# Graph aggregation: 64 instead of 57 dense count blocks in the two later aggregations, 14 of them built late

**Trace summary.** One profiled execution on the slowest core, in us unless ns is written; L12 is line 12 of the kernel. 1 busy time (PEld: TensorE's weight loads), 2 busy tenths in 40 slices (PEclk: granted clock), 3 DMA queues, 4 the chain that ended last, 5 costly groups with the idle time before them and its releaser, 6 DMA issues.

```text
span 4926.4 us, 70338 instructions
## 1 busy us (share of the span) xinstructions
PE 3633.7 (74%) x24900; PEld 2923.6 (59%) x24900; DVE 2478.8 (50%) x7221; ACT 1992.1 (40%) x3896; POOL 2878.0 (58%) x2841
## 2 busy tenths in 40 slices
PE   0067677787788778777777777877887777777777
PEld 0045444455455445555677777777776777777777
DVE  4587556665566656565344344534433333333333
ACT  1423344444454444444344344534543333333333
POOL 7226545555545555553566666666646666666665
PEclk9978889998999989999888888888988888788888
DMA  5252333333333334335554555555575555555554
GB/s 161 61 126 82 91 103 113 109 115 112 117 118 112 115 115 128 115 118 181 192 165 158 178 177 170 160 182 179 168 235 180 183 170 183 168 183 184 171 181 141
DMA packets 380662, 726.70 MB, mean 148 GB/s; under 512 B 71170, under 2 KB 288359, under 8 KB 359327
## 3 DMA queue, kind: packets, MB, share of 16 engines
q0 software_dynamic: 130960, 325.58, 23.1%
q1 hardware_dynamic: 191270, 361.69, 21.4%
q10 hardware_dynamic: 58080, 34.88, 2.4%
HBM read 559.52 MB, written 163.30 MB: 147 GB/s over the span
## 4 chain that ended last, share of the span: by engine, by line
PE 61%; another core or an unknown queue 14%; issue 8%; DVE 8%; ACT 6%; DMA 1%; POOL 1%; ACTq 0%; DVEq 0%; POOLq 0%
PE ps L1684 43%; PE ps L1648 8%; PE ps L1589 7%; ACT cast_r L1352 3%; ACT arena L1236 2%; DVE arena L1981 2%; DVE arena L1976 2%; PE ps L1624 2%; DVE cast_r L2159 1%; DMA table<-arena 1%; POOL arena L1426 1%; PE ps L1602 0%; PE ps L1614 0%; DVE S_r L1998 0%
## 5 line engine op out<-in xcount | busy, mean ns | idle before, releaser
L1451 POOL DMA_INDIRECT ring_r<-parts,arena x1636 | 1666.1, 1018 | 939.1 <-issue 452.5
L1684 PE MATMUL ps<-Xr,cast_r 128*128 128x256 f32 (+1 forms) x11172 | 1802.1, 315 | 529.1 <-ACT cast_r L1352 230.0
L1684 PEld LDWEIGHTS ps<-Xr,cast_r 128*128 128x128 f32 x11172 | 1628.2, 215 | 618.0 <-issue 289.1
L1451 POOL DMA_INDIRECT arena<-parts,arena x984 | 1040.9, 1058 | 824.0 <-PE ps L1589 533.8
L1352 ACT ACTIVATE cast_r<-arena 128x896 fp32r<-128x896 fp8e3 x912 | 849.0, 949 | 1443.5 <-PE ps L1684 947.1
L1648 PE MATMUL ps<-arena 128*128 128x196 bf16 (+1 forms) x5102 | 1088.3, 248 | 437.2 <-issue 215.7
L1236 ACT ACTIVATE arena<-ps 128x392 fp8e3<-128x392 f32 x1824 | 876.8, 499 | 1215.7 <-PE ps L1648 822.6
L1684 PE MATMUL ps<-arena 128*128 128x388 bf16 x4900 | 1236.1, 348 | 39.7 <-DVEq L2055 30.5
L2159 DVE CAST cast_r<-arena 128x896 fp32r<-128x896 fp8e3 x684 | 439.2, 645 | 1430.6 <-PE ps L1684 857.3
L1648 PEld LDWEIGHTS ps<-arena 128*128 128x128 bf16 x5102 | 495.6, 104 | 756.6 <-issue 331.8
L1976 DVE TENSOR_TENSOR arena<-arena 128x384 bf16<-128x384 bf16 (+4 forms) x1394 | 511.2, 398 | 659.0 <-PE ps L1648 475.7
(11 more groups left out here) (187 smaller groups left out, 1695.3 us busy)
## 6 DMA issues: line engine op xcount, KB each, us to landing
arena<-counts SPq DMA_DIRECT2D x103, 1568.0 KB
counts<-arena SPq DMA_DIRECT2D x57, 1568.0 KB
ring_r<-parts,arena POOLq DMA_INDIRECT x1636
Xr<-parts SPq DMA_DIRECT2D x28, 896.0 KB, 12.2
arena<-table SPq DMA_DIRECT2D x294, 64.0 KB
arena<-parts,arena POOLq DMA_INDIRECT x984
parts<-arena ACTq DMA_DIRECT2D x110, 128.0 KB
parts<-arena SPq DMA_DIRECT2D x86, 128.0 KB
```

The lines of the kernel that those rows point to most:

```text
L1451: pool.indirect_dma_start(to, None, parts_of[nth], bass.IndirectOffsetOnAxis(ap=tail_idx[:, i, first + c:first + c + 1], axis=0)).then_inc ...
L1684: m = pe.matmul(bank(b, 0, w), counts_of, rows_of, start=e == 0, stop=e == tiles - 1, skip_group_check=True)
```

**Starting point.**

- time, median of 3 runs: 4923.69 us (4913.39 to 4923.85)
- profiled execution, own time: 4928.31 us
- its span: 4926.4 us
- TensorE busy: 3633.7 us, 74%
- VectorE busy: 2478.8 us, 50%
- ScalarE busy: 1992.1 us, 40%
- GpSimd busy: 2878.0 us, 58%
- mean granted TensorE clock: 0.881
- moved by DMA: 726.70 MB, mean 148 GB/s

**Reference program.**

```python
def _L0_gnn_ref(x, edge_index, edge_attrs, W1_w, W1_b):       # from_, to_ = src, dst
    deg = segment_sum(ones, to_, n)
    deg_inv = where(deg > 0, 1.0 / sqrt(deg), 0.0)
    norm = deg_inv[from_] * deg_inv[to_]
    x_i, x_j = x[from_], x[to_]
    m_j = norm[:, None] * (x_j + x_j * x_i @ W1_w.T + W1_b)
    out = segment_sum(m_j, to_, n)
    return where(out >= 0, out, NEG_SLOPE * out)

def _sage_conv(h, src, dst, W_self, W_neigh, b):
    agg = segment_sum(h[src], dst, n)
    deg = segment_sum(ones, dst, n)
    mean_neigh = agg / maximum(deg, 1.0)[:, None]
    return h @ W_self.T + mean_neigh @ W_neigh.T + b

h = maximum(_layernorm(x), 0.0)
x = x + _L0_gnn_ref(h, edge_index, edge_weight, W1_w, W1_b)
h = maximum(_layernorm(x), 0.0)
h1 = relu(_sage_conv(h, src, dst, W_self0, W_neigh0, b0))
x = x + _sage_conv(h1, src, dst, W_self1, W_neigh1, b1)
```

**Change tried.**

`STEPS` goes from (50, 57, 57) to (50, 64, 64): 64 dense blocks and 34 tail tiles in the two later aggregations. In each, 157 of 818 gathers and their products go, and 7 x 98 dense products come. The 14 late blocks are built for the steps 8, 12, ..., 60 of the second aggregation. Their records are turned in seven turns (in the steps 2, 4, 13, 21, 29, 37 and 45) instead of four, and GpSimd lands those of the third turn and later ones between the gathers, each some steps after the turn two before it, instead of all at one place. The rows of edge ends are split at 10 instead of 9 halves in the preparation.

```diff
--- before.py
+++ after.py
@@ -32,7 +32,7 @@
 EPS = 1e-5
 SLOPE = 0.01
 BANK = 512
-STEPS = (50, 57, 57)
+STEPS = (50, 64, 64)
 GROUPS = STEPS[0]
 HEAD = GROUPS * P
 TAIL_EDGE = 283264
@@ -202,7 +202,7 @@
             so_far[m % RING[nth]] += subs[u][2]
             gathered_to.append(so_far[m % RING[nth]])
 
-    built_in = [{}, dict(zip((8, 15, 22, 29, 36, 43, 50), range(STEPS[0], STEPS[1]))), {}]
+    built_in = [{}, dict(zip(range(8, 8 + 4 * (STEPS[1] - STEPS[0]), 4), range(STEPS[0], STEPS[1]))), {}]
     due_at, tail_at, dense_at, order, rank_at, places = [], [], [], [], [], []
     for nth in range(3):
         steps = STEPS[nth]
@@ -414,7 +414,7 @@
         first_li, first_hi = (part(SLOTS, dt=I32) for _ in range(2))
         zero = part(deepest_tail)
         assert place[0] <= arena_cols
-        SPLIT_AT = 9 * HALF
+        SPLIT_AT = 10 * HALF
         GOES = (0, 3, 7, 11, halves)
         first_block = len(batches[0][2])
         first_rows = (P, deepest[0] * first_block - P)
@@ -609,9 +609,9 @@
         sequence += [(1, e) for e in range(early // 2, tiles)] + [(s, e) for s in range(2, STEPS[2]) for e in range(tiles)]
         drain_after = ({10: [0], 18: [1], 26: [2], 50: [3, 4, 5], 58: [6], 66: [7]}, {18: [0, 1, 2], 26: [3], 34: [4]})
         last_ticks = [dict(zip((8, 28, 48, 62, 76, 82, 87, 91, 94, 96, 97), ticks_of(nth, STEPS[nth] - 1))) for nth in range(3)]
-        turned_by = [{}, dict(zip((2, 4, 17, 31), range(batches_to[0], batches_to[1]))), {}]
+        turned_by = [{}, dict(zip((2, 4) + tuple(range(13, 8 * (batches_to[1] - batches_to[0]) - 3, 8)), range(batches_to[0], batches_to[1]))), {}]
         turn_at = [{tiles * s + 44: k for s, k in turned_by[nth].items()} for nth in range(3)]
-        assert batches_to == [n_batches - 4, n_batches, n_batches] and len(last_ticks[0]) == EMPTY + 2 and at(1, 3) is None and at(2, 3) is None
+        assert len(turned_by[1]) == n_batches - batches_to[0] and batches_to[1:] == [n_batches, n_batches] and len(last_ticks[0]) == EMPTY + 2 and at(1, 3) is None and at(2, 3) is None
 
 
         under = [sorted({min(a // (HALF * W0 * 2), halves) for a in (c * HALF * ROWS * 4, (c + 1) * HALF * ROWS * 4 - 1)}) for c in range(halves)]
@@ -625,6 +625,9 @@
         by_vector = [g % 7 in (1, 3, 5) for g in range(len(stream))]
         casts_to = [[int(a) for a in np.cumsum([v == k for v in by_vector])] for k in (False, True)]
         plain_to = [halves - 1 + int(a) for a in np.cumsum([c < halves - 1 for _, _, c in stream])]
+
+        turns = {k: s for s, k in turned_by[1].items()}
+        land_before = {next(n for n in range(first_sub[1], n_subs) if due_at[1][n] >= (turns[k - 2] + 2) * tiles): k for k in turns if k - 2 in turns}
 
         def built_at(w, g):
 
@@ -1144,7 +1147,7 @@
                         for k in range(3):
                             sp.wait_ge(s_x1st[k], 16 * thirds(tiles, k))
                         for k in range(2):
-                            sp.wait_ge(s_counts[k], 16 * max(stores_to[g] for s, g in built_in[1].items() if stage_of(1, s) == k))
+                            sp.wait_ge(s_counts[k], 16 * max([GROUPS // 2] + [stores_to[g] for s, g in built_in[1].items() if stage_of(1, s) == k]))
                     load_first(nth)
                     for s in range(STEPS[nth] - 1):
                         for j in ticks_of(nth, s):
@@ -1213,7 +1216,7 @@
                 act.wait_ge(s_scaled, go + 1)
                 for n in range(GOES[go], GOES[go + 1]):
                     first_part(n)
-                    if n == 5:
+                    if n == 6:
                         act.wait_ge(s_prepared_pe, 4)
                         act.activation(rows_a[0:SPLIT_AT, :], bank(7, 0, P, SPLIT_AT), ACT.Copy).then_inc(s_prepared_act, 1)
             second_part(halves - 1)
@@ -1490,10 +1493,9 @@
                     for k in range(3):
                         pool.wait_ge(s_pst[k], stored(k, nth * tiles))
                     for n in range(first_sub[nth], n_subs):
-                        if n == first_sub[nth] + 6 * RING[1]:
-                            for k in range(batches_to[nth - 1] + 2, batches_to[nth]):
-                                pool.wait_ge(s_recps, k - 1)
-                                land(k)
+                        if nth == 1 and n in land_before:
+                            pool.wait_ge(s_recps, land_before[n] - 1)
+                            land(land_before[n])
                         gather(nth, n)
                 pool.wait_ge(s_prepared_dve, 8)
                 pool.partition_all_reduce(worst_all[:, :], worst[:, :], P, bass.bass_isa.ReduceOp.max).then_inc(s_all, 1)
@@ -1750,7 +1752,7 @@
                             subgroup(nth, n)
                             n += 1
                         if i in turn_at[nth]:
-                            pe.wait_ge(s_evict, evicts_of[STEPS[nth - 1] - 1])
+                            pe.wait_ge(s_evict, evicts_of[max([GROUPS - 1] + [g for at_s, g in built_in[1].items() if at_s <= s])])
                             turn_records(turn_at[nth][i])
                         product(nth, s, e)
                         if s + 1 in built_in[nth]:
```

**Outcome.** Run time went down by 4.4%.

The median of 10 runs is 4707.56 us (4671.83 to 4730.71) against 4923.77 us for the kernel before: ratio 0.9557, 95% interval 0.9526 to 0.9588, 4.4% faster. The profiled execution's span is 4693.6 us.

What follows compares the result with a forecast made beforehand. It took TensorE to bound the two later aggregations, with gathers close behind. From 4924 us, plus 158 for matmuls, plus 50 for builds, less 55 for shorter waits, it forecast about 5077 us, range 4940 to 5180.

Steps and rivals of the forecast that it cites:

- TensorE bounds both; gathers come close to the pace without setting it: In the two later aggregations TensorE sets the time, 21.6 us a step in the third; GpSimd's gathers fill 205.07 of 300 us.
- the 137.7 us in which GpSimd stood with no releaser named: Later aggregations: of 1100 us GpSimd stands 137.7 us in waits that no gather explains.
- 158 us for 1058 more matmuls: Both later aggregations: 686 dense products in, 157 tail matmuls out, net 529 more, twice, at 0.150 us each: 158 us added.
- 50 us for seven more builds: Second aggregation: seven more blocks built, 64 visits each, charged 7 us apiece, about 50 us added.
- a tenth of the idle time, 55 us in all: Fewer gathers shorten waits: a tenth of roughly 290 us idle TensorE time in each later aggregation returns, 55 us in all.
- The rival: Gathers set the later aggregations' pace, 1.51 us each; removing 314 saves up to 470 us, ending near 4840 us; faster 0.16.

**Why the prediction was wrong.**

It forecast 5077 us, 3% slower, with 4940 to 5180 us as the range; the kernel took 4707.56 us, 4.4% faster.

**The main cause.** In the two later aggregations the number of gathers set the time, and the change takes away 157 of 818 in each. With those 157 not issued, and 57 dense steps left as they were, the kernel before became 8.6% faster (ratio 0.9144, 0.9098 to 0.9191). Five kernels with 57 dense steps, whose gathers were 818 or 661, whole or half as wide, or with a short break between groups, all took 1.47 to 1.50 us per gather in the third aggregation. Two more, in which memsets broke the gathers' succession for 1.2 us or more, took 1.55 and 1.66 us, with GpSimd's own time near its limit. The added dense blocks and late builds gave back about half of what the gathers saved: 0.9557 - 0.9144 = 0.041 of the time, some 203 us.

**The step that failed: "TensorE bounds both; gathers come close to the pace without setting it".** It rested on three readings: TensorE was busy for 0.76 of the stretch, it waited for casts and never for a gather, and GpSimd's time showed gaps. The first two were read rightly, and the conclusion was wrong, since the waits for casts were themselves for the most part the price of the gathers. With 157 gathers fewer and the same casts, TensorE's waits ahead of dense products in the third aggregation fell from 288.9 to 150.8 us. The third reading was wrong: the 137.7 us in which GpSimd stood with no releaser named, which the prediction took for room to spare, were waits for TensorE, since nothing but a tail product's signal holds a gather there. At 4231.72 us of the trace before, for one, that signal came 2.7 us after the drawn end of the tail product.

**The terms of the sum.** The price of the work came out as forecast in sum: 158 us for 1058 more matmuls and 50 us for seven more builds are 208 us, against some 203 us between the ratios of the change and of the kernel that only leaves out the 157 gathers (their intervals allow about 28 us either way). How the 203 us divide isn't shown, and in part the agreement is luck: 0.150 us was the price of a matmul at the old clock, and after the change it was 0.133 to 0.136 us. The mis-sized term is what comes back: "a tenth of the idle time, 55 us in all". The two traces have it as follows, second and third aggregation together. Matmuls: 912 and 486 more at the old 0.147 and 0.149 us each are 206 us added. TensorE's idle time: 108.6 and 140.3 us less. The faster matmuls: 7823 x 0.0110 and 6693 x 0.0155 us are 190 us less. That is 206 - 249 - 190 = -233 us, the difference of the spans. So 439 us came back instead of 55.

**The clock added to the gain.** Behind the stalls TensorE ran at the lower of its two levels (1.2 and 2.4 GHz). From 4216 to 4220 us of the trace before its granted clock was 1.00; it then stood still for 3.45 us before 4227.18 and for 2.38 us before 4232.49 us, and from 4228 to 4236 us the clock was 0.50. The 28 matmuls from 4232.49 us on took 5.95 us, while 24 ahead of the stalls, from 4217.11 us on, took 3.02 us.

```profile
4232.49 5.95 PE L1684 MATMUL ps<-Xr,cast_r 128*128 128x256 f32 x28 [2.38 <-ACT cast_r L1352]
...
4216.00:4220.00 4.00, 4.00 (x35) 3.93 (x34) 0.04 (x1) 0.95 (x1) 3.09 (x4) 1.00 0.55 131
...
4228.00:4232.00 4.00, 2.11 (x10) 1.81 (x9) 0.43 (x1) 0.51 (x1) 0.97 (x2) 0.50 0.23 66
4232.00:4236.00 4.00, 3.51 (x16) 3.51 (x17) 2.54 (x7) 2.35 (x4) 3.09 (x4) 0.50 0.27 82
```

With 157 gathers fewer and the dense work unchanged, 86 of the 223 us that the third aggregation lost were faster matmuls. After the change, with the waits halved, the granted clock of the third aggregation rose from 0.84 to 0.92 of 2.4 GHz. The prediction took 0.150 us per matmul for a constant, though it was a result of the waits. The Trainium skill, TensorE: Matmul & The Clock Gate, section "HAM oscillation — how this bites in real kernels", describes this loss for waits on DMA, idle gaps between bursts that send the array back to the lower clock; the trace agrees, with these numbers, and the waits here were for casts.

**The rival was right in kind.** The prediction's strongest way to the other side, gathers that set the pace at 1.51 us each, held: 1.48 us before, and 1.3 us saved per gather taken away (413 us, 8.6% of 4825, for 314). It had the dense work fill "most" of what was saved, to end at 4840 us; it filled half.

**How the gathers do it: settled in part.** Not by their bytes: with rows half as wide the time stayed (1.0009, 0.9979 to 1.0038). Not by want of buffers: with three groups ahead instead of four the time stayed (0.9990). Partly by GpSimd's own time, 1.31 us a gather with its gap. With a long break (three memsets, a gap of 1.24 us) after each group of four or five gathers GpSimd had no time left, the aggregation lengthened to 1267 us, and TensorE openly waited 359 us for gathers. But not by that time alone: with 157 gathers replaced by memsets of like duration the kernel was still 5.6% faster (0.9436, 0.9394 to 0.9477), and its third aggregation of 1099 us stood near GpSimd's floor, 115 us below the kernel before. The rest went with late completions of TensorE: a cast started 1.38 us in the mean before the change, and 0.78 us after it, behind both the drawn end of its product and the end of what its own engine did before. That lateness grows with the length of an unbroken run of gathers was my theory, and it fell in the form that any break helps: with one memset after each group, a gap of 0.49 us instead of the usual 0.305 us, the runs were half as long, the waits for casts stayed at 284 us, and the kernel was 1.2% slower. That a longer break is needed wasn't ruled out: in the two kernels with gaps of 1.24 and 1.50 us lateness was 0.16 and 0.24 us. They are also the two in which TensorE waited for gathers (359 and 195 us in the third aggregation), and in the six others, where it hardly did, lateness was 0.78 to 1.48 us; no run tells these two apart. What holds the completions back stays open.

**What to carry to other kernels.**

An engine that never shows up as the end of a wait can still set the pace; take away some of its work, leave everything else, and look whether the time moves, before calling it hidden. Where two engines both stand idle for a tenth of the time or more, with "issue" or an unknown releaser as the reason, neither is yet shown to be the bound. A time per matmul that was read at a granted clock well below 1 is not a price: it falls when the waits do.

**What the runs showed of the hardware.**

TensorE's completions can arrive many microseconds after the drawn ends of its matmuls (12 us for the signal that came at 4231.47 us in the trace before) while GpSimd issues indirect gathers on other buffers, and with 157 of 818 gathers not issued and nothing else changed the casts' mean lateness, counted from the drawn end of the product or from the engine's being free, fell from 1.38 to 0.88 us. From 4231.47 us on, 2.3 us after the end of GpSimd's last gather, five late signals arrived within 0.32 us. The number of gathers is not all: with 818 and a gap of 1.24 us after every four or five, lateness was 0.16 us. An indirect gather of 128 rows takes GpSimd the same time with rows of 512 bytes as of 1024 bytes (1.01 us in the mean in the third aggregation, and a gap of 0.305 us).
